# One-hot rows for the sums over relations: sixteen in one bf16 comparison of repeated operands

### Which function is being tuned?

```
seg = dst * r + etype
seg_max = jax.ops.segment_max(score, seg, num_segments=n * r)
...
ex = jnp.exp(score - seg_max[seg])
denom = jax.ops.segment_sum(ex, seg, num_segments=n * r)
```

### What does the change do?

VectorE makes the rows of 16 slots of a chunk instead of 12, in one instruction instead of 12. The instruction compares two tensors, both read with repetition: the row of numbers 0 to 127, repeated for each slot, and a bf16 copy of the destinations, each repeated 128 times. The copy is made once ahead of the loop. ScalarE makes the rows of 4 slots instead of 8. GpSimd and TensorE do what they did.

```diff
                 iota_b = sb(done, "iota_b", [P, P], BF16)
+                dloc_b = sb(done, "dloc_b", [P, SP], BF16)
...
-                OWN = 12
+                OWN = 16
...
                         link(dve.tensor_copy(iota_b[:, :], iota_row[:, :]))
+                        link(dve.tensor_copy(dloc_b[:, :], dloc_e[:, :]))
...
                                 dve.wait_ge(read[b].sem, read[b].at(i))
-                                for s in range(OWN):
-                                    last = dve.tensor_scalar(one4[:, b, s, :], iota_b[:, :],
-                                                             dloc_e[:, bass.ds((i * 2 + b) * CB + s, 1)], None, ALU.is_equal)
-                                last.then_inc(hot[b].sem, 1)
+                                dve.tensor_tensor(one4[:, b, 0:OWN, :], iota_b[:, :].unsqueeze(1).to_broadcast([P, OWN, P]),
+                                                  dloc_b[:, bass.ds((i * 2 + b) * CB, OWN)].unsqueeze(2).to_broadcast([P, OWN, P]),
+                                                  ALU.is_equal).then_inc(hot[b].sem, 1)
```

### Where does the old version spend its time?

How to read it: one execution, slowest core, us unless ns; L and a number is a source line. 1 busy time by engine, 2 the same in 40 slices (tenths; PEclk the granted TensorE clock), 3 DMA queues, 4 the chain that set the end, 5 groups by cost and what they waited for, 6 DMA issues and landing times. The chain is left out here.

```text
span 6661.9 us, 93676 instructions
## 1 busy us (share of the span) xinstructions
PE 3422.4 (51%) x18824; PEld 2781.3 (42%) x18825; DVE 3645.3 (55%) x8734; ACT 2153.7 (32%) x5703; POOL 3621.0 (54%) x3902
## 2 busy tenths in 40 slices
PE   6666666776556556637777603533333353223322
PEld 3666566664555455525444303322223232223222
DVE  4666666666666666657888799522223322223223
ACT  2554554543555555534555408200000020000001
POOL 2555555543665555612666405366666636666664
PEclk9787878788777767667999855766665675666665
DMA  5454445444333333321122100211111131111111
GB/s 189 135 151 142 150 140 151 143 132 161 105 110 109 111 105 109 112 81 49 61 63 62 44 0 4 103 44 45 45 45 45 45 105 43 45 45 45 45 45 53
DMA packets 360397, 569.47 MB, mean 85 GB/s; under 512 B 86165, under 2 KB 235826, under 8 KB 359730
## 3 DMA queue, kind: packets, MB, share of 16 engines
q0 software_dynamic: 139728, 314.68, 16.5%
q1 hardware_dynamic: 220514, 253.28, 11.4%
HBM read 508.81 MB, written 58.86 MB: 85 GB/s over the span
## 5 line engine op out<-in xcount | busy, mean ns | idle before, releaser
L896 POOL DMA_INDIRECT ring<-kv_table,idx x1568 | 1539.6, 982 | 1084.4 <-DMA ring<-kv_table,idx 662.6
L2385 POOL DMA_INDIRECT rows_in<-rel_table,idx x1568 | 1492.9, 952 | 782.6 <-issue 384.0
L1464 PE MATMUL ps_s<-rows_in,onehot 128*128 x3520 | 720.3, 388 | 1566.5 <-SPq L2403 1324.8
L1464 PEld LDWEIGHTS ps_s<-rows_in,onehot 128*128 128x128 f32 x3520 | 671.8, 292 | 1615.1 <-issue 1612.7
L1503 DVE TENSOR_TENSOR acc<-acc,ps_s 128x128 f32 x880 | 251.0, 285 | 1417.1 <-PE ps_s L1464 1395.6
L1040 PE MATMUL ps_s<-pv,lent 128*128 128x136 f32 x3520 | 755.4, 363 | 6.1 <-DVE acc L1112 4.5
L1050 PE MATMUL ps_q<-queries,st 128*128 x3520 | 588.9, 325 | 304.1 <-DVE st L1118 133.6
L1473 DVE TENSOR_SCALAR onehot<-iota_row,dloc_e,ewn_e 128x128 f32<-128x128 f32 x1772 | 548.0, 357 | 255.6 <-issue 156.8
L1040 PEld LDWEIGHTS ps_s<-pv,lent 128*128 128x128 f32 x3520 | 660.5, 262 | 32.8 <-DVE acc L1112 19.2
L1050 PEld LDWEIGHTS ps_q<-queries,st 128*128 128x128 f32 x3520 | 521.0, 227 | 357.4 <-issue 354.8
L1129 DVE TENSOR_TENSOR key<-ps_q,key 128x528 f32<-128x528 f32 x440 | 306.6, 706 | 602.1 <-PE ps_q L1050 250.8
(11 more groups left out here) (371 smaller groups left out, 4832.1 us busy)
## 6 DMA issues: line engine op xcount, KB each, us to landing
dl_row<-dloc_slots SPq DMA_DIRECT2D x132, 640.0 KB, 3.9
eb<-in_edge_attr SPq DMA_DIRECT2D x440, 128.0 KB
ring<-kv_table,idx POOLq DMA_INDIRECT x1568
rows_in<-rel_table,idx POOLq DMA_INDIRECT x1568
rel_table<-y_out SPq DMA_DIRECT2D x24, 1024.0 KB, 4.2
flags<-flag_rows SPq DMA_DIRECT2D x88, 168.0 KB
lo_row<-lo_rows SPq DMA_DIRECT2D x32, 288.0 KB
from_src<-score_table,idx POOLq DMA_INDIRECT x400
```

Source lines behind the costliest of these rows:

```text
L896: pool.indirect_dma_start(ring3[:, s % (2 * RING), :], None, kv_table, bass.IndirectOffsetOnAxis(ap=idx[:, s:s + 1], axis=0))\
L1464: last_mm = pe.matmul(to, one(n, j), ring_rows(places[m], j), start=(j == 0), stop=(j == 1))
L2385: pool.indirect_dma_start(rows3[:, t, :], None, table, bass.IndirectOffsetOnAxis(ap=idx[:, t:t + 1], axis=0))\
```

### How fast was the old version?

| What | Value |
|---|---|
| time, median of 3 runs | 6681.44 us (6676.32 to 6685.36) |
| the profiled execution's own time | 6664.0 us |
| span of the profiled execution | 6661.9 us |
| instructions | 93676 |
| busy: TensorE / weight loads | 3422.4 us (51%) / 2781.3 us (42%) |
| busy: VectorE / ScalarE / GpSimd | 3645.3 us (55%) / 2153.7 us (32%) / 3621.0 us (54%) |
| first one-hot row begun, last one begun by VectorE | 3984.4 us, 4145.1 us |

### What was predicted before the run?

VectorE, stretched by GpSimd, was taken to bound the loop. Excluding each other, comparison and products cost 4.25 us a chunk, 187 us for 156 over 44 chunks, plus 0.6 us copy: 31 us more, predicted 6711 us, range 6655 to 6730.

### What happened to the run time?

New time over old: 1.0031, so close to no change.

| What | Before | After |
|---|---|---|
| time, median of 25 runs each, taken side by side | 6676.32 us | 6696.70 us |
| ratio, with 95% interval | | 1.0031 (1.0022 to 1.0040) |
| the profiled execution's own time / its span | 6664.0 / 6661.9 us | 6691.5 / 6689.4 us |
| loop, first to last matmul begun | 3993.9 to 4148.4 = 154.5 us | 3990.6 to 4166.8 = 176.2 us |

What follows compares the result with a forecast made beforehand.

Steps and rivals of the forecast that it cites:

- The exclusion: In the loop, VectorE's comparisons and GpSimd's products exclude each other: 0.42 us a row beside GpSimd against 0.125 without.
- The price of the comparison: VectorE's one comparison of 2048 elements a chunk: about 2.29 us at 1.04 ns an element, no faster bf16 rate.
- The sum: A loop chunk under exclusion: 2.29 + 2.21 us, less about 0.25 us, gives 4.25 us; 187 us over 44 chunks.
- 0.25 us of overlap: Taken off each chunk's sum because GpSimd's start overlaps the comparison: about 0.25 us.
- the copy ahead of the loop: Making the copy was to add 0.6 us to the time, beside the loop's growth.
- The bound of the loop before: VectorE's 528 comparisons fill 156.2 us almost without idle time, 3.55 us a chunk, and TensorE waits for them.
- the 156 us that the forecast started from: The loop's time before the change, filled by VectorE's comparisons; 187 us was forecast in its place.
- The other side, 46 us faster: GpSimd not held up by the long comparison: chunk about 2.5 us, time 6635 us; faster by over 0.2% had 0.24.
- second in line: ScalarE's eight rows of a chunk, of which the change takes four; said to no longer matter.

### Why was the prediction right in its direction and mechanism, and wrong about the floor?

The change made the kernel slower by 20 us (ratio 1.0031, 1.0022 to 1.0040), where 31 us was forecast.

The main cause is that VectorE's long comparison, with both inputs in SBUF, and GpSimd's products exclude each other. GpSimd's 132 products of unchanged size went from 736 to 1404 ns in the mean, the longest from 0.83 to 2.79 us, and GpSimd became full at 4.10 us a chunk, where a chunk of the loop had taken 3.57 us. With the repeated row moved from SBUF to PSUM (and from bf16 to f32), the comparison still took 2.29 us, the products took 0.726 us again, and the loop went back from 176.2 to 154.3 us. This much is shown; whether the place of the row or its type did it is not separated.

- **The exclusion.** The prediction read it from the row rate of the short comparisons: 5 rows begun in 2.09 us beside GpSimd, 8 in 1.00 us without. It carried that over to a comparison with two tensor inputs, and that was right; what changed is who pays. Before, the short comparisons grew (from 0.24 up to 0.82 us) and GpSimd's products took 0.83 us at most; after, the products grew. The Trainium skill, "SBUF — State Buffer", section "Who interferes with whom", says that a VectorE instruction with two SBUF inputs contends with a GpSimd instruction that reads SBUF; the runs agree, 1404 ns with two and 726 ns with one.
- **The price of the comparison.** 2.29 us was forecast at 1.04 ns an element, with no gain from bf16 because a single number is repeated. The shortest took 2.293 us, the mean 2.517 us. With a row repeated in place of a number, at the same size, it took 1.225 us. The Trainium skill, "Vector Engine (DVE) Microarchitecture Reference", section "5.1 Performance modes — why throughput varies by op and dtype", has both: one element read again and again by an operation on two 2-byte tensors runs at the plain rate, a row read again and again at twice that. Here the two durations differ by a factor of 1.87.
- **The sum.** Comparison and products were to cost 2.29 + 2.21 us less 0.25 us of overlap, 4.25 us a chunk. The trace shows 4.10 us: 2.293 + 3 x 0.722 us less 0.36 us of overlap, and a loop 21.7 us longer where 31 was forecast. The mis-sized term is the overlap, for which no row gave a figure, together with a product of 0.722 us where the mean of 0.736 us was counted. The 0.15 us a chunk makes 6.6 of the 9.3 us between forecast and loop; the rest is the copy ahead of the loop (0.6 us) and the loop's two ends.
- **The bound of the loop before.** That VectorE bounds the loop and TensorE waits for it was half wrong. The row it rested on put 84.1 us of TensorE's idle time on "issue" and only 13.8 us on VectorE. TensorE's own sequence (loading ten window numbers, then 20 matmuls at addresses taken from them) took 3.55 us a chunk, as long as VectorE took. Two kernels show it: the one with the repeated row in PSUM, where nothing excludes, and the one with a repeated row in place of repeated numbers, whose comparison took 1.225 us. They stopped at 3.56 and 3.57 us a chunk, with TensorE's idle time put down to "issue". Taking the window numbers out as well brought the first to 2.20 us a chunk, less than comparison and products would take one after the other (2.28 + 2.17 us), and the time to 6610.0 us against 6672.9 us (ratio 0.9901, 0.9865 to 0.9937). Taking them out of the kernel before brought nothing (0.9999, 0.9980 to 1.0019), since VectorE, and ScalarE beside it, still took about 3.5 us. As VectorE and TensorE took the same time before, the 156 us that the forecast started from came out right all the same; as to this step that was luck.
- **The other side, 46 us faster.** It could not have come about. Without exclusion the time equals that of the kernel before (1.0005, 0.9984 to 1.0026), because TensorE's sequence is the next limit. The chance of 0.24 for faster rested on that step.
- **ScalarE.** It was called second in line before the change; it was about as full as VectorE (138.62 and 139.91 us of 140). After the change its relief no longer mattered, as forecast: it idled 93.7 us for TensorE's release.

The two halves of the change, each alone: sixteen short comparisons in place of twelve cost as much as the change (1.0040, 1.0020 to 1.0060), and twelve rows in one comparison cost nothing measurable (1.0015, 0.9997 to 1.0033). It is the greater amount of VectorE's work beside GpSimd that cost the time, and not the form.

### What carries over to other kernels?

Add up the work of VectorE and GpSimd where an instruction of one holds up the other: moving work to VectorE from an engine that takes no part in this, here ScalarE (387 ns a row before, 389 after), can then lengthen a loop although VectorE's busy time falls. An untouched engine whose same-sized instructions become longer in the trace is the sign of it, and moving one operand to PSUM can tell it from a wait; here that left the instruction at 2.29 us. Before forecasting a gain, look for the next limit: TensorE's idle time that ended with "issue" was here its own sequence, and no faster producer shortened it.

### What did the runs show of the hardware?

- Reading 2048 elements of one input from PSUM (f32) in place of SBUF (bf16) left the comparison at 2.29 us.
- Beside GpSimd's products, 16 short bf16 comparisons a chunk filled VectorE for 4.16 us (183.0 us over 44 chunks), and 12 for 3.51 us (154.4 us) where TensorE's window numbers were out of the way: 0.16 us for each further row, where the trace shows 0.24 us for one, as neighbouring ones overlap.
- At the same granted clock of 0.50, 20 matmuls at fixed addresses were begun and done in 0.98 us, and at addresses from registers in 1.39 to 1.46 us; the gap ahead of them, with the loading of ten numbers, was 1.7 us ahead of the first chunk of a pass, where the loop turns, and 2.55 us ahead of the second, where it doesn't. Why the second is longer, and how the gap divides between the loading and the rest, wasn't tried.
